# Third layer norm moved into the stage that makes y, and norms two to four without a mean

## What was changed

The stage of x2 now takes the statistics of y where y is made, three steps behind those of x2, with one variance, one root and one inverse a step for the rows of x2 and of y together. It scales y into two idle buffers and stores that as the third table; the table of y is gone, and so is `nodes3`, its load, its norm and its store. The first aggregation holds the edge stream alone. A preparation in the first stage takes the row means out of the weights and biases, so that the sums before norms two to four have no mean; those norms then only scale (`ACT.Copy` with a scale for each row), without a shift.

```diff
-            "x2": dict(front=["rcs", "rc0", "rc1", "pre", "newd"] + norm("e"), rings=dict(gathered=J, own=1, stored=1)),
-            "nodes2": dict(front=["n_rcs", "n_rc0", "n_rc1", "n_pre", "x2tp", "x2tc", "h1p", "h1tc", "h1tp", "h1c", "yp", "y", "n_row"] + norm("n"),
-                           rings=dict(n_in=2, n_out=1, n_h1=1, n_y=1), steps=DENSE_STEPS),
+            "x2": dict(front=["rcs", "rc0", "rc1", "pre", "newd"], rings=dict(gathered=J, own=1, stored=1)),
+            "nodes2": dict(front=["n_pre", "x2_bn", "x2tp", "x2tc", "h1p", "h1tc", "h1tp", "h1c", "yp", "y", "y_bn", "n_row", "x3_row"],
+                           rings=dict(n_in=2, n_out=1, n_h1=1, n_x3=1), steps=DENSE_STEPS),
+            "roots2": dict(front=["all_ve", "all_rt", "all_rc"], rings={}, steps=DENSE_STEPS + Y_LAG),
...
-            "nodes3": dict(front=norm("n") + ["n_row"], rings=dict(n_in=1, n_out=1), steps=DENSE_STEPS),
...
+        x3_rows = [wide(gate), wide(bc)]
...
+        def root_cols(c):
+
+
+            first = isinstance(c.k, int) and c.index() < Y_LAG
+            ended = isinstance(c.k, int) and c.index() >= DENSE_STEPS
+            return slice(DJ + J if ended else 0, DJ + J if first else 2 * DJ + J)
+
+        def with_y(lag, stage):
+
+            return (lag, stage, DENSE_STEPS + Y_LAG)
...
-            def store_y(g):
-                wait_done(sp, D["y"], g)
+            def store_x3(g):
+                wait_done(sp, D["x3_row"], g)
                 for lo, hi in parts(g):
-                    sp.dma_start(node_rows(y_nodes, 0, g)[lo:hi], node_y[lo:hi, g.b, :, :]).then_inc(D["n_y"].sems[g.b], 16)
+                    sp.dma_start(node_rows(x3_table, SLOTS, g)[lo:hi], x3_rows[g.b][lo:hi, :, :]).then_inc(D["n_x3"].sems[g.b], 16)
 
             _, store = dump_and_store(L, x2_table)
-            pipeline(sp, DENSE_FULL, [nodes(5, store_h1), nodes(5, store_y), nodes(3, store_nodes(D, x2_table, SLOTS))]
+            pipeline(sp, DENSE_FULL, [nodes(6, store_x3), nodes(5, store_h1), nodes(3, store_nodes(D, x2_table, SLOTS))]
                      + edges((3, store), (0, load_own(L, L["pre"], x1_table, own_rows, L["own"]))) + [nodes(0, load_x1_sums)])
 
 
-            L, D = flow["sage1"], flow["nodes3"]
+            L = flow["sage1"]
             wait_all(sp, flow["x2"]["stored"])
-            wait_all(sp, flow["nodes2"]["n_out"])
-            wait_all(sp, flow["nodes2"]["n_y"])
             _, store = dump_and_store(L, h1_table)
-            pipeline(sp, DENSE_FULL, edges((0, load_own(L, L["tr_b"], x2_table, own_rows, L["own"])))
-                     + [nodes(0, load_nodes(D, y_nodes, 0, "n_row"))]
-                     + [nodes(2, store_nodes(D, x3_table, SLOTS))] + edges((3, store)))
+            pipeline(sp, STEPS, edges((0, load_own(L, L["tr_b"], x2_table, own_rows, L["own"])), (3, store)))
...
+            def scaled_rows(L, k, rows, to, made, out_ring=None, used=(), ready="rc"):
+
+
+                def make(g, jn=None):
+                    pn, jn = dense_p(g) if k == "n" else P, jn or (J if k == "e" else DJ)
+                    if out_ring:
+                        wait_drained(act, L[out_ring], g)
+                    for signal in used:
+                        wait_free(act, L[signal], g)
+                    wait_done(act, L[f"{k}_{ready}"], g)
+                    for j in range(jn):
+                        last = sc.activation(to[0:pn, g.b, j, :], rows[0:pn, g.b, j, 0:F], ACT.Copy,
+                                             scale=NORM[k][1][0:pn, g.b, j:j + 1])
+                    last.then_inc(L[made].sem, 1)
+                return make
...
-            pipeline(act, DENSE_FULL, [
-                nodes(3, nodes_copy_x2t), nodes(4, nodes_copy_h1), nodes(3, nodes_relu),
-                nodes(2, normed_rows(D, "n", node_in, node_out, "n_row", "n_out", ("x2tp", "y")))]
-                + edges((2, normed_rows(L, "e", pre, new_rows, "newd", "stored")))
-                + [nodes(1, roots(D, "n"))] + edges((1, roots(L, "e"))))
+            R = flow["roots2"]
+
+            def nodes_x2(g):
+                pn = dense_p(g)
+                wait_drained(act, D["n_out"], g)
+                wait_free(act, D["x2tp"], g)
+                wait_free(act, D["y"], g)
+                wait_done(act, R["all_rc"], g)
+                for j in range(DJ):
+                    last = sc.activation(node_out[0:pn, g.b, j, :], node_in[0:pn, g.b, j, :], ACT.Copy, scale=x2_root[0:pn, g.b, j:j + 1])
+                last.then_inc(D["n_row"].sem, 1)
+
+            def slots_x2(g):
+                wait_drained(act, L["stored"], g)
+                wait_done(act, R["all_rc"], g)
+                for j in range(J):
+                    last = sc.activation(new_rows[:, g.b, j, :], pre[:, g.b, j, :], ACT.Copy, scale=x2_root[:, g.b, DJ + j:DJ + j + 1])
+                last.then_inc(L["newd"].sem, 1)
+
+            def nodes_x3(g):
+                pn = dense_p(g)
+                wait_drained(act, D["n_x3"], g)
+                wait_part(act, R["all_rc"], g, Y_LAG + 1)
+                for j in range(DJ):
+                    at = DJ + J + j
+                    last = sc.activation(x3_rows[g.b][0:pn, j, :], node_y[0:pn, g.b, j, :], ACT.Copy, scale=x2_root[0:pn, 1 - g.b, at:at + 1])
+                last.then_inc(D["x3_row"].sem, 1)
+
+            def all_roots(c):
+                wait_done(act, R["all_ve"], c)
+                at = x2_root[:, c.b, root_cols(c)]
+                sc.activation(at, at, ACT.Sqrt).then_inc(R["all_rt"].sem, 1)
+
+            pipeline(act, DENSE_FULL, [nodes(3, nodes_copy_x2t), nodes(4, nodes_copy_h1), nodes(3, nodes_relu), nodes(2, nodes_x2)]
+                     + edges((2, slots_x2)) + [nodes(5, nodes_x3), with_y(1, all_roots)])
...
-            D = flow["nodes3"]
-            pipeline(act, DENSE_FULL, [nodes(1, roots(D, "n"))] + edges((2, h1_rows))
-                     + [nodes(1, normed_rows(D, "n", node_in, node_out, "n_row", "n_out"))]
-                     + edges((1, sage_relu), (0, sage_copies)))
+            pipeline(act, STEPS, edges((2, h1_rows), (1, sage_relu), (0, sage_copies)))
...
-            pipeline(act, DENSE_FULL, [nodes(1, roots(D, "n")), nodes(1, normed_rows(D, "n", node_in, node_out, "n_row", "n_out"))]
+            pipeline(act, DENSE_FULL, [nodes(1, roots(D, "n")), nodes(1, scaled_rows(D, "n", node_in, node_out, "n_row", "n_out"))]
...
-            new_x4_tiles = normed_rows(L, "a", node_y, wide_new, "newd", "scattered")
+            new_x4_tiles = scaled_rows(L, "a", node_y, wide_new, "newd", "scattered")
...
+            def zero_row_means(g):
+
+
+                centred = (natural["w_gat"], w2l_t, w2r_t, outw_sb, local3_bc)
+                for i, w in enumerate(centred):
+                    v.reduce_sum(mean_cols[:, i:i + 1], w[:, :], axis=AX)
+                link(v.reduce_sum(bias_means[:, :], bias_rows[:, :, :], axis=AX))
+                v.tensor_scalar(mean_cols[:, :], mean_cols[:, :], -1.0 / F, None, ALU.mult)
+                link(v.tensor_scalar(bias_means[:, :], bias_means[:, :], -1.0 / F, None, ALU.mult))
+                for i, w in enumerate(centred):
+                    v.tensor_scalar(w[:, :], w[:, :], mean_cols[:, i:i + 1], None, ALU.add)
+                link(v.tensor_tensor(bias_rows[:, :, :], bias_rows[:, :, :], bias_means[:, :, None].to_broadcast([3, 2, F]), ALU.add))
...
             def make_x2(g):
-                sums_works, norm_works = [], []
-                if not (isinstance(g.k, int) and g.index() >= DENSE_STEPS):
-                    wait_landed(dve, D["n_in"], g)
-                    wait_free(dve, D["n_row"], g)
-                    sums_works.append((D, ("n_rcs", "n_rc0", "n_rc1", "n_pre"), g, node_in, node_sums, node_recip, node_in, dense_p(g), DJ))
-                    norm_works.append((D, "n", g, node_in, dense_p(g), DJ))
+                pn = dense_p(g)
+                wait_landed(dve, D["n_in"], g)
+                wait_free(dve, D["n_row"], g)
+                v.tensor_reduce(x2_recip[0:pn, g.b, 0, 0:DJ], node_sums[0:pn, g.b, :, F:F + 3], axis=AX, op=ALU.add)
                 wait_landed(dve, L["own"], g)
                 wait_landed(dve, L["gathered"], g)
                 wait_free(dve, L["newd"], g)
-                sums_works.append((L, ("rcs", "rc0", "rc1", "pre"), g, own_rows, sums, edge4, pre, P, J))
-                norm_works.append((L, "e", g, pre, P, J))
-                add_means(*sums_works)
-                moments(*norm_works)
+                v.tensor_reduce(x2_recip[:, g.b, 0, DJ:DJ + J], sums[:, g.b, :, F:F + 3], axis=AX, op=ALU.add).then_inc(L["rcs"].sem, 1)
+                wait_done(dve, L["rcs"], g)
+                v.tensor_scalar_max(x2_recip[:, g.b, 0, :], x2_recip[:, g.b, 0, :], 1e-30).then_inc(L["rc0"].sem, 1)
+                wait_done(dve, L["rc0"], g)
+                v.reciprocal(x2_recip[:, g.b, 1, :], x2_recip[:, g.b, 0, :]).then_inc(L["rc1"].sem, 1)
+                wait_done(dve, L["rc1"], g)
```

(140 more changed lines are left out.)

10 lines of the change are left out of this document (removed).

## The computation

```python
x = layernorm(x + edge_messages(x, edge_attr, W, b))   # sigmoid(z) * leaky(z), summed by dst
x = layernorm(x + attention(x, kernel, att))           # softmax over the edges that share a key
x = layernorm(x + sage(x))                             # h = relu(mean(x)W1l + b1 + xW1r); mean(h)W2l + b2 + hW2r
x = layernorm(x + heads(x))                            # 4 heads, layernorm with gamma and beta, silu, out_w, out_b
# layernorm(x) = (x - mean(x)) / sqrt(var(x) + 1e-5)
```

## Where the time went without the edit

| what | value |
|---|---|
| time, median of 3 runs | 2995.42 us (2993.88 to 3000.87) |
| span of the profiled execution | 3006.1 us |
| PE busy | 1807.8 us (60%) |
| DVE busy | 2283.2 us (76%) |
| ACT busy | 2025.1 us (67%) |
| POOL busy | 1892.8 us (63%) |
| DMA moved | 650.54 MB, mean 216 GB/s |
| DMA share from 1275 to 1725 us | 0.91, 325 GB/s |
| DMA share from 1725 to 2025 us | 0.87, 287 GB/s |

### Its profile

How to read it: one execution, slowest core, us unless ns; L and a number is a source line. 1 busy time by engine, 2 the same in 40 slices (tenths; PEclk the granted TensorE clock), 3 DMA queues, 4 the chain that set the end, 5 groups by cost and what they waited for, 6 DMA issues and landing times.

```text
span 3006.1 us, 52096 instructions
## 1 busy us (share of the span) xinstructions
PE 1807.8 (60%) x9371; PEld 1345.6 (45%) x9371; DVE 2283.2 (76%) x8672; ACT 2025.1 (67%) x5239; POOL 1892.8 (63%) x1801
## 2 busy tenths in 40 slices
PE   5676666454455443777777666665775666635552
PEld 4665655333333332554544433334654555524442
DVE  7878888766666663777777688885886899888883
ACT  5888888444343442787777688883554888858885
POOL 7777776688888886433333366646775766426765
PEclk8777777677677765799888898997998888855555
DMA  6988998333333333899999788986886888834441
GB/s 204 305 297 293 299 297 282 89 62 62 63 58 62 62 62 70 286 338 340 318 335 329 284 274 291 300 280 192 260 258 202 296 295 289 272 122 160 159 159 50
DMA packets 286383, 650.54 MB, mean 216 GB/s; under 512 B 54376, under 2 KB 87795, under 8 KB 286315
## 3 DMA queue, kind: packets, MB, share of 16 engines
q1 hardware_dynamic: 207531, 536.49, 51.9%
q0 software_dynamic: 78784, 113.38, 17.1%
HBM read 342.76 MB, written 310.83 MB: 217 GB/s over the span
## 4 chain that ended last, share of the span: by engine, by line
DVE 17%; ACT 13%; issue 9%; DMA 9%; PE 8%; DVEq 1%; POOL 1%; SPq 1%; ACTq 0%; POOLq 0%
ACT node_out L1212 7%; DVE n_stats L1500 4%; DMA acc_dump<-acc 4%; PE ps L1045 3%; DMA node_in<-x_table 3%; DMA node_in<-y_nodes 2%; ACT node_x2t L1212 2%; DVE acc L1553 2%; PE ps L1056 2%; DVE node_in L2001 1%; PE ps L1165 1%; DVE node_in L1863 1%; DVE fix_acc L1939 1%; ACT node_x2t L1313 1%; PE ps L1038 1%
## 5 line engine op out<-in xcount | busy, mean ns | idle before, releaser
L1212 ACT ACTIVATE node_out<-node_in,n_shift,n_root 128x128 f32<-128x128 f32 (+1 forms) x1176 | 470.0, 486 | 91.2 <-DVE n_shift L1517 91.2
L760 POOL DMA_INDIRECT sums<-gat_sums,dst_safe_i x196 | 185.7, 947 | 307.0 <-DVE pre L1863 252.9
L828 POOL DMA_INDIRECT gat_sums<-sums,add_idx x196 | 321.0, 1638 | 66.8 <-issue 58.8
L881 POOL DMA_INDIRECT out_dram<-node_x2t,out_index x196 | 210.6, 1074 | 169.2 <-ACT node_x2t L1212 109.4
L1500 DVE BATCH_NORM_STATS2 n_stats<-node_in 128x6 f32<-128x256 f32 (+1 forms) x784 | 279.1, 418 | 29.0 <-DMA node_in<-y_nodes 15.9
L768 POOL DMA_INDIRECT src_rows<-x_table,row_i x200 | 200.8, 1004 | 127.7 <-issue 53.0
L768 POOL DMA_INDIRECT sums<-x_table,row_i x192 | 191.9, 999 | 95.5 <-issue 50.3
L760 POOL DMA_INDIRECT own_rows<-x_table,row_i x196 | 192.3, 981 | 65.9 <-issue 54.6
L768 POOL DMA_INDIRECT own_rows<-in_x_dram,dst_safe_i x196 | 192.4, 981 | 59.8 <-issue 57.0
L760 POOL DMA_INDIRECT src_rows<-in_x_dram,src_i x196 | 190.6, 973 | 60.3 <-issue 60.3
L1221 ACT ACTIVATE t_a<-ps 128x512 f32<-128x512 f32 (+1 forms) x198 | 116.9, 590 | 150.0 <-PE ps L925 149.8
(11 more groups left out here) (364 smaller groups left out, 6657.5 us busy)
## 6 DMA issues: line engine op xcount, KB each, us to landing
x_table<-node_out SPq DMA_DIRECT2D x144, 512.0 KB
own_rows<-x_table SPq DMA_DIRECT2D x245, 256.0 KB, 3.1
node_in<-x_table SPq DMA_DIRECT2D x96, 512.0 KB
x_table<-new_rows SPq DMA_DIRECT2D x147, 256.0 KB
gat_sums<-node_x2t SPq DMA_DIRECT2D x49, 528.0 KB
acc_dump<-acc SPq DMA_DIRECT2D x98, 264.0 KB
node_sums<-gat_sums SPq DMA_DIRECT2D x48, 528.0 KB
node_in<-in_x_dram SPq DMA_DIRECT2D x48, 512.0 KB
```

What stands on the lines that cost most here:

```text
L760: g_.indirect_dma_start(out=to[:, g.b, j, 0:width], out_offset=None, in_=tab, in_offset=bass.IndirectOffsetOnAxis(ap=indices(j), axis=0)). ...
L828: g_.indirect_dma_start(out=gat_sums[:, :], out_offset=bass.IndirectOffsetOnAxis(ap=add_idx[:, g.b, j:j + 1], axis=0), in_=sums[:, g.b, j, ...
L881: g_.indirect_dma_start(out=out[:, :], out_offset=bass.IndirectOffsetOnAxis(ap=out_index[:, t:t + 1], axis=0), in_=wide_new[:, g.b, j, :], ...
L1212: last = sc.activation(to[0:pn, g.b, j, :], rows[0:pn, g.b, j, 0:F], ACT.Identity, bias=NORM[k][2][0:pn, g.b, j:j + 1], scale=root[0:pn, j ...
```

## Forecast, written ahead of the run

In the stage of x2 no engine was full, ScalarE and VectorE running in step with two buffers; the edge stream left alone should be bound by GpSimd's gathers. 2995 + 53 - 66 - 10 + 2 = about 2974 us, 8 in 10 between 2925 and 3012.

## Timing with the edit

Change in run time: -2.4%.

The changed kernel takes 2927.09 us, the median of 4 runs (2922.76 to 2929.95), against 2996.48 us for the kernel before beside it: the ratio is 0.9759, 95% interval 0.9732 to 0.9786, some 70 us faster. The profiled executions have spans of 3006.1 us before and 2921.0 us after. The trace of before is longer than every timed run of that kernel and the trace of after is the shortest of its four runs, so the two traces differ by 85.1 us where the medians differ by 69.4 us.

What follows compares the result with a forecast made beforehand.

Steps and rivals of the forecast that it cites:

- The removed node stream: First aggregation: without the node stream a step falls from 6.34 us to 5.0 us, bound by GpSimd's gathers, saving 66 us.
- The norm of y in the stage of x2: Stage of x2: ScalarE's net 1.35 us more a step costs 1.0 us a step, 49 us, plus 4 us longer drain.
- The other side: Stage of x2: all ScalarE's added rows and new waits show, 12.1 us a step, 3015 us; slower by over 0.3%: 0.19.
- The later stages: Later stages: VectorE loses a 0.17 us shift a step, ScalarE 0.08 us a row, much hidden; 10 us saved.
- The preparation: The change's added preparation costs some 2 us.

## Afterwards

### Why the prediction was right on the side and wrong on the size

The forecast was 2974 us, some 21 us faster; measured were 2927 us, about 70 us faster, just inside the lower end of the range (2925 to 3012 us). Of its terms one was mis-sized by far.

- **The removed node stream, forecast 66 us: held, its pace in part by luck.** The first aggregation was to fall from 6.34 us a step to about 5.0 us, bound by GpSimd's gathers. It fell from 333.6 to 265.4 us, 68.2 us less. GpSimd had waited 61.2 us of 260 us for sums on VectorE; after the change it waited 0.3 us of 210 us, and its busy and issue time was 1.26 us a gather, 5.03 us a step. This is the main cause of the measured gain, and it was shown by itself: with only that stream left out of the kernel before, and the third norm of the nodes with it, the kernel took 2930.1 us, 68.3 us less than the 2998.4 us beside it. The pace of 5.0 us was partly luck: the gathers' busy and issue time before added up to 4.75 us a step, which would have saved 49 x 1.59 = 78 us, and no reason was given for taking 5.0. Issue came to 0.23 us a gather before, beside the waits for sums, and to 0.30 us after, which makes up the difference.
- **The norm of y in the stage of x2, forecast 53 us of cost: this step failed.** The stage took 520.2 us after, against 518.2 us before, and 509.2 us in a second trace with the same instructions for it: 2 to 11 us of cost. The upper figure fits the times better: the traces show 68.2 + 12.8 = 81.0 us saved in the first aggregation and the last stage, and the medians show 69.4 us, some 12 us less. Most of it is the drain, from the stage's last gather to the next stage's first, forecast at 4 us longer: 36.8 us, against 29.1 and 29.3 us in the other two traces. The steps themselves, forecast at 49 us of cost, took 483.4 us from the first gather to the last, against 489.1 and 479.9 us.

  The step said that ScalarE would get 1.35 us more work a step and that about 0.4 us of its idle time could take in work. It got 38.5/39 = 1.0 us more (each of the 20 scaled rows added 0.31 us instead of the 0.32 us reckoned with, 0.2 us of the difference), and its idle time took in all of it: waits fell from 81.3 to 43.5 us over 39 steps, which is 1.0 us a step. The error was to count as free only a part of the wait for variances and to take as fixed the wait for the h1 product, the TensorE matmul whose result ScalarE's relu reads. ScalarE, in the middle of the loop, had waited because it came early; given more work it comes later, and finds variances and transposes done. From 1300 to 1700 us the waits for them went from 27.0 us to none, and that for the product from 52.3 to 43.5 us. VectorE, which had waited 46.9 us for loads and 30.8 us for roots there, waited 46.1 us for ScalarE's scaled rows of y after the change.

  With seven of the eight rows of y that ScalarE scales for each partition and step left out of the changed kernel, the waits for variances and transposes came back and the kernel gained only 28.2 us for 106 us of work taken away. The order of instructions was the changed one there, so the rows and not the order had taken in the waits.
- **The other side, 3015 us by 12.1 us a step on ScalarE: it did not come about, but little was left.** The step stayed at 400/39 = 10.26 us. ScalarE has no slack left in the changed stage: 356.5 us busy and 43.5 us of one wait make up 400 us. With a bias operand of zero on the 20 scaled rows of a step, 0.09 us more for each, the changed kernel took 3082.8 us, more than the 2998.4 us of the kernel before. So the move gains only with rows that take no bias, although norms that only scale, put alone into the kernel before, gave just 37.6 us.
- **The later stages, forecast 10 us: about right.** The last stage fell by 12.8 us, the scores by none (319.3 and 320.2 us). Norms that only scale, put alone into the kernel before, gave 13.9 us in the last stage. ScalarE's rows there went from 485 to 388 ns each, 7 in each of 28 steps, which is about 0.09 x 7 x 28 = 18 us of work. That these rows lay on the path, and not the shift that VectorE lost, is not shown.
- **The preparation, forecast 2 us:** nothing of it shows; the part ahead of the stage of x2 took 1182.7 to 1187.6 us in the four traces that have it, and 1186.6 and 1188.6 us in the two that have not.

What stays open: what holds the stage of x2 near 510 us when ScalarE has slack. On the kernel before, norms that only scale left it at 506.3 us, with waits for loads, variances and transposes side by side; no run separates the loop of loads through the two buffers from VectorE's load or the traffic.

### What to carry to other kernels

Before pricing work that is added to an engine, look at what ends each of its waits: here, waits for results of engines that run in step with it shrank as it got busier (81.3 to 43.5 us), and its busy time plus the one wait for a product of its own copies (356.5 + 43.5 us of 400 us) was what bounded it. Removing a stream from a stage that another engine can carry at its own pace is worth about the difference of the two paces times the steps; here the busy and issue time of that engine before the change gave 78 us, for 68.2 us measured. Work moved into a stage should be made as short as it can be first, for past the slack it can cost more than its own length: 1.8 us a step of longer rows cost 3.4 us here.

### What the runs showed of the hardware

- The clock nearly doubled the price of extra ScalarE work. With a bias operand on the changed kernel's scaled rows, TensorE sat idle for 2.51 us a step ahead of the h1 product; in the step read closely the granted clock was 0.96 over the idle stretch and 0.56 over the product, so most of the product ran at the lower of the two levels, 1.2 GHz, and took 3.54 us. In the changed kernel TensorE idled 0.63 us, the clock was 1.00 and the product took 1.98 us. ScalarE waits for that product, so its own lateness lengthened its wait, from 1.1 to 2.7 us a step. The changed kernel has low stretches too (0.60 from 1405.0 to 1409.3 us), but on other work of TensorE, for which ScalarE did not wait. The Trainium skill, page "TensorE: Matmul & The Clock Gate", section "What's actually happening", says that the clock has two levels and goes by how busy the engine has been of late; these traces agree.
- A bias operand costs ScalarE time. The same 128x128 row took 487 ns with a bias and a scale for each partition and 393 ns with the scale alone, 94 ns apart. The Trainium skill, page "ScalarE: Activation LUTs", section "What ACT_TABLE_LOAD costs", puts each such operand at about 93 ns; the trace agrees.
- A gather of 128 rows keeps GpSimd busy for 0.96 us whether the DMA engines are 0.88 busy (before, 1740 to 2000 us) or 0.50 busy (after, 1740 to 1950 us). Issue adds 0.30 us where GpSimd waits for nothing else (after); before, the issue shown beside the waits for sums is 0.23 us a gather.
